# Two-layer transformer kernel: other places for V, swap, residual sum, normalisation and banks, and the transposed scores issued ahead of the scores

**Profiler page.** How to read it: one execution, slowest core, us unless ns; L and a number is a source line. 1 busy time by engine, 2 the same in 40 slices (tenths; PEclk the granted TensorE clock), 3 DMA queues, 4 the chain that set the end, 5 groups by cost and what they waited for, 6 DMA issues and landing times.

```text
span 2105.9 us, 45183 instructions
## 1 busy us (share of the span) xinstructions
PE 1850.1 (88%) x17232; PEld 1502.7 (71%) x17232; DVE 1506.2 (72%) x2613; ACT 1279.1 (61%) x2026; POOL 521.4 (25%) x425
## 2 busy tenths in 40 slices
PE   4568999989999999999998989998989898988986
PEld 4347878778777777877777877887666666666663
DVE  4546777777777777777677776676777777777774
ACT  2235666667567566666666756666666666666663
POOL 2322221222222222222122221001222222222224
PEclk9868999999999999999999999999999999999997
DMA  5344434444344344444443534444767676666762
GB/s 166 72 71 77 82 76 87 73 76 91 74 80 81 77 83 81 81 81 75 89 79 69 95 66 78 72 81 83 140 115 135 111 136 117 124 129 111 138 111 66
DMA packets 177158, 196.32 MB, mean 93 GB/s; under 512 B 21489, under 2 KB 146961, under 8 KB 176306
## 3 DMA queue, kind: packets, MB, share of 16 engines
q1 hardware_dynamic: 176946, 193.44, 48.9%
HBM read 49.60 MB, written 25.23 MB: 36 GB/s over the span
## 4 chain that ended last, share of the span: by engine, by line
PE 49%; issue 12%; DVE 11%; SPq 8%; ACT 8%; DMA 7%; POOL 5%; DVEq 0%; POOLq 0%; ACTq 0%
PE d_bank L258 10%; PE d_bank L260 8%; PE d_bank L259 8%; PE o_bank L328 7%; PE s_pair L303 7%; PE d_bank L264 6%; DMA qk_sw<-qk 6%; SPq L1369 5%; DVE mx L647 4%; PE t_pair L317 3%; POOL qk L1278 2%; ACT ath L1045 2%; DVE nmr L688 2%; DVE qk_hl L780 2%; ACT probs L1008 1%
## 5 line engine op out<-in xcount | busy, mean ns | idle before, releaser
L647 DVE TENSOR_REDUCE mx<-s_pair 128x4 f32<-128x1024 f32 x512 | 626.5, 1224 | 320.2 <-PE s_pair L303 319.9
L1008 ACT ACTIVATE probs<-t_pair 128x1024 f32<-128x1024 f32 x512 | 525.4, 1026 | 405.4 <-PE t_pair L317 403.5
L258 PE MATMUL d_bank<-nbh,wh 128*128 128x256 f32 x1024 | 306.7, 299 | 52.4 <-DVE x_mids L761 52.4
L303 PE MATMUL s_pair<-stack 48*128 48x256 f32 x2048 | 270.4, 344 | 51.7 <-DVE mx L647 30.1
L259 PE MATMUL d_bank<-nbh,wl 128*128 128x256 f32 x1024 | 293.4, 287 | 0.0
L260 PE MATMUL d_bank<-nbl,wh 128*128 128x256 f32 x1024 | 292.9, 286 | 0.0
L328 PE MATMUL o_bank<-probs,val 128*17 128x256 f32 x4096 | 288.7, 402 | 0.0
L303 PEld LDWEIGHTS s_pair<-stack 48*128 48x128 f32 x2048 | 161.3, 195 | 162.2 <-DVE mx L647 74.5
L258 PEld LDWEIGHTS d_bank<-nbh,wh 128*128 128x128 f32 x1024 | 197.5, 193 | 90.6 <-issue 86.1
L317 PE MATMUL t_pair<-stack 49*128 49x256 f32 x2048 | 214.4, 288 | 2.9 <-ACT probs L1008 2.7
L1274 POOL TENSOR_TENSOR qk_sw<-qk_sw,rope 128x512 f32<-128x512 f32 x64 | 112.1, 1752 | 409.2 <-DMA qk_sw<-qk 409.2
(11 more groups left out here) (126 smaller groups left out, 3888.3 us busy)
## 6 DMA issues: line engine op xcount, KB each, us to landing
stack<-qk_hl SPq DMA_DIRECT2D x768, 128.0 KB, 4.5
qk_sw<-qk SPq DMA_DIRECT2D x256, 64.0 KB, 2.2
x_in<-in_x SPq DMA_DIRECT2D x32, 256.0 KB, 2.7
x_res<-in_x SPq DMA_DIRECT2D x32, 256.0 KB, 3.0
mid<-x_ffn SPq DMA_DIRECT2D x32, 256.0 KB, 4.9
mid_n<-x_nrm SPq DMA_DIRECT2D x32, 256.0 KB, 4.8
x_in<-mid_n SPq DMA_DIRECT2D x32, 256.0 KB, 6.0
x_res<-mid SPq DMA_DIRECT2D x32, 256.0 KB, 4.5
```

What stands on the lines that cost most here:

```text
L258: mm(o, ah, bh, start=start and k == 0, stop=False, skip_group_check=True)
L303: last = mm(s_bank[par][:, q * S:(q + 1) * S], stack[p0:p0 + ROWS, r, sl, 0, q * P:(q + 1) * P], stack[p0:p0 + ROWS, r, sl, 1, :], start=T ...
L647: V.tensor_reduce(mx[:, half, :, s::HALF].rearrange("p q c -> p c q"), s_pair[:, :, :].rearrange("p c (q k) -> p c q k", q=TT), AX_X, ALU. ...
L1008: A(probs[:, g % 2, :, h:h + 2, :].rearrange("p k j q -> p j k q"), t_pair[:, :, :].rearrange("p c (k q) -> p c k q", k=TT), ACT.Exp, scal ...
```

**Timings so far.**

| what | value |
|---|---|
| median of 3 runs | 2107.71 us (2102.04 to 2112.26) |
| the profiled execution, own time | 2107.69 us |
| its span | 2105.9 us |
| TensorE (PE) busy | 1850.1 us, 88% |
| VectorE (DVE) busy | 1506.2 us, 72% |
| ScalarE (ACT) busy | 1279.1 us, 61% |
| GpSimd (POOL) busy | 521.4 us, 25% |
| one maximum (L647 DVE), mean of 512 | 1224 ns |
| one exponential (L1008 ACT), mean of 512 | 1026 ns |
| granted TensorE clock, 100 to 1300 us and 1480 to 2080 us | 0.96 and 0.96 of full speed |

**Reference program.**

```python
# layer 0, per sequence
nx = rmsnorm(x) * w1 * (1 + scale1) + shift1          # scale, shift from the condition
q, k, v = nx @ wq + bq, nx @ wk + bk, nx @ wv + bv
q, k = rope(q), rope(k)
attn = softmax(q k^T / 4) v                           # 16 heads
x = x + attn @ wo + bo
nx = rmsnorm(x) * w2 * (1 + scale2) + shift2
x = x + (gelu(nx @ w_gate) * (nx @ w_up)) @ w_down    # width 1024
# layer 1, per sequence
h = gamma * (layernorm(x) * g + b) + beta
attn = softmax(q k^T) / 16 v                          # no rope
h1 = attn @ Wp + bp + x
out = gamma * (layernorm(h1) * g + b) + beta + h1
```

**Patch.** In every slot `scores_t(i - 1)` is issued ahead of `scores(i)`. In the long steps: V is taken out of PSUM in slot 0, ahead of `qk_higher(i, 1)`; the second swap of a job is issued ahead of the loads; the residual sum stands in slot 4, ahead of the fifth maximum; the statistics of job i+2 stand in slot 3, `shiftN` in slot 6, `scaleN` in slot 7, and the store of the normalised rows in the next step. In the short steps: `attn_low` stands ahead of the second pair of `qk1_lower`; the bank numbers are rotated; the last normalisation is done as (x - mean) * gamma on VectorE and then times the reciprocal deviation on ScalarE, in slot 7 ahead of the exponential, in place of (x - mean) * reciprocal deviation on VectorE and times gamma on GpSimd. In both, the division by the softmax sums is one reciprocal and one product for both token tiles, over two adjacent banks.

```diff
-SHORT_BANKS = {"mB": 2, "q0": 1, "o0": 2, "o1": 0, "q1": 1, "mA": 0, "oT": 2, "V": 0, "TA": 2, "out": 0}
+SHORT_BANKS = {"mB": 0, "q0": 2, "o0": 0, "o1": 1, "q1": 2, "mA": 1, "oT": 0, "V": 1, "TA": 0, "out": 1}
...
-        d_bank = [ctx.enter_context(nc.psum_tensor(f"d_bank{k}", [P, 512], F32)) for k in range(3)]
+        d_banks = ctx.enter_context(nc.psum_tensor("d_banks", [P, 3, 512], F32))
+        d_bank = [d_banks[:, k, :] for k in range(3)]
...
             def attend(i, sl):
+                if on(i - 1):
+                    scores_t(i - 1, sl)
                 if on(i):
                     scores(i, sl)
-                if on(i - 1):
-                    scores_t(i - 1, sl)
...
+            def gainB(j):
+                wait(dve, n.gs_loaded, j - B, 16, 16)
...
                 for tt in range(TT):
-                        V.tensor_scalar(x_ffn[:, tt, :], mid_of(j)[:, tt, :], mv[1][:, tt, 0:1], rstd[1][:, tt:tt + 1],
-                                        ALU.subtract, ALU.mult).then_inc(n.scaledB, 1)
+                    V.scalar_tensor_tensor(out=x_ffn[:, tt, :], in0=mid_of(j)[:, tt, :], scalar=mv[1][:, tt, 0:1],
+                                           in1=gs[:, 0, :], op0=ALU.subtract, op1=ALU.mult).then_inc(n.scaledB, 1)
...
             def norm_o(j):
...
-                for tt in range(TT):
-                    o = bank(j, f"o{tt}")[:, :].rearrange("p (h c) -> p h c", c=32)
-                    wait(dve, n.o_turned, j, 2, tt + 1)
-                    V.reciprocal(rc[:, tt, :], o[:, :, HD]).then_inc(n.rc_made, 1)
-                    wait(dve, n.rc_made, j, 2, tt + 1)
-                    V.scalar_tensor_tensor(out=attn[:, tt, :].rearrange("p (h c) -> p h c", c=HD), in0=o[:, :, 0:HD],
...
+                first = bank_number(j, "o0")
+                o = d_banks[:, first:first + TT, :].rearrange("p t (h c) -> p (t h) c", c=32)
+                wait(dve, n.o_turned, j, 2, 2)
+                V.reciprocal(rc[:, :], o[:, :, HD]).then_inc(n.rc_made, 1)
+                wait(dve, n.rc_made, j, 1, 1)
+                V.scalar_tensor_tensor(out=attn[:, :, :].rearrange("p t (h c) -> p (t h) c", c=HD), in0=o[:, :, 0:HD],
...
@@ VectorE, long_step
                     if sl == 3:
                         if on(i - 2):
                             attn_low(i - 2)
-                        if on(i - 3, 0):
-                            gate_up(i - 3, 0)
                         if on(i - 4, 0):
                             moments(i - 4, 2, n.msN, False)
-                    if sl == 4:
-                        if on(i + 1, 1):
-                            qk1_lower(i + 1, 0)
                         if on(i + 2, 0):
                             sumsA(i + 2)
                             moments(i + 2, 0, n.msA, True)
                         if on(i - 3, 0):
+                            gate_up(i - 3, 0)
+                    if sl == 4:
+                        if on(i + 1, 1):
+                            qk1_lower(i + 1, 0)
+                        if on(i - 3, 0):
                             hid_lower(i - 3, 0)
                         if on(i + 1, 0):
                             times_cos(i + 1, 0)
-                        if on(i - 4, 0):
-                            shiftN(i - 4)
-                    if sl == 5:
                         if on(i - 2):
                             add_res(i - 2)
+                    if sl == 5:
+                        if on(i - 2, 0):
+                            sumsB(i - 2)
...
@@ VectorE, short_step
                     if sl == 5:
+                        if on(i - 2):
+                            attn_low(i - 2)
                         if on(i + 1):
                             qk1_lower(i + 1, 1)
-                        if on(i - 2):
-                            attn_low(i - 2)
                     if sl == 6 and on(i - 3):
-                        scaleB(i - 3)
+                        gainB(i - 3)
...
@@ ScalarE
+            def scale_row(j):
+                wait(act, n.scaledB, j, 2, 2)
+                wait(act, n.rstdB, j, 1, 1)
+                for tt in range(TT):
+                    A(x_ffn[:, tt, :], x_ffn[:, tt, :], ACT.Copy, scale=rstd[1][:, tt:tt + 1]).then_inc(n.scaled_row, 1)
...
@@ ScalarE, long_step
+                        if on(i):
+                            take_v(i)
...
                     if sl == 1:
                         if on(i, 0):
                             qk_higher(i, 1)
-                        if on(i):
-                            take_v(i)
...
@@ ScalarE, short_step
                     if sl == 7 and on(i + 2):
                         norm_highA(i + 2)
+                    if sl == 7 and on(i - 3):
+                        scale_row(i - 3)
                     if on(i - 1):
                         exps(i - 1, sl)
...
@@ GpSimd
             def finish_row(j):
-                wait(pool, n.scaledB, j, 2, 2)
-                G.tensor_tensor(x_ffn[:, :, :], x_ffn[:, :, :], gs[:, 0:1, :].broadcast_to([P, TT, D]),
-                                ALU.mult).then_inc(n.scaled_row, 1)
-                wait(pool, n.scaled_row, j - B, 1, 1)
+                wait(pool, n.scaled_row, j - B, 2, 2)
...
@@ SyncE, long_step
+                if on(i, 0) and i > 0:
+                    swap(i, 1)
                 if on(i + 2):
                     load_x(i + 2)
                 if on(i - 2):
                     load_res(i - 2)
-                if on(i, 0) and i > 0:
-                    swap(i, 1)
+                if on(i - 5, 0):
+                    store_norm(i - 5)
```

More of the change, by code:

```diff
@@ L169, in build_program @@
         zero = sb("zero", [P, TT])
-        rc = sb("rc", [P, TT, H])
+        rc = sb("rc", [P, TT * H])
         gs, x_out = qk_sw[:, 0], qk_sw[:, 1]
@@ L334, in o_turn @@
                 for tt in range(TT):
-                    o = take_bank(j, f"o{tt}", n.o_normed, 2 * j + tt + 1)
+                    o = take_bank(j, f"o{tt}", n.o_normed, j + 1)
                     for g in range(4):
@@ L346, in turn_attn @@
             def turn_attn(j):
-                wait(pe, n.o_normed, j, TT, TT)
+                wait(pe, n.o_normed, j, 1, 1)
                 turn_rows(take_bank(j, "oT", n.a_low, j + 1), attn, n.a_turned)
@@ L697, in scaleB @@
                 wait(dve, n.rstdB, j, 1, 1)
-                if on(j, 0):
-                    wait(dve, n.a_turned, j, 1, 1)
-                elif j == B:
+                wait(dve, n.a_turned, j, 1, 1)
+                for tt in range(TT):
+                    V.tensor_scalar(xn[:, tt, :], mid_of(j)[:, tt, :], rstd[1][:, tt:tt + 1], None,
+                                    ALU.mult).then_inc(n.scaledB, 1)
+            def gainB(j):
+                wait(dve, n.gs_loaded, j - B, 16, 16)
+                if j == B:
                     wait(dve, n.stored, B - 1, 16, 16)
@@ L734, in norm_o @@
                 wait(dve, n.a_turned, j - 1, 1, 1)
-                for tt in range(TT):
-                    o = bank(j, f"o{tt}")[:, :].rearrange("p (h c) -> p h c", c=32)
-                    wait(dve, n.o_turned, j, 2, tt + 1)
-                    V.reciprocal(rc[:, tt, :], o[:, :, HD]).then_inc(n.rc_made, 1)
-                    wait(dve, n.rc_made, j, 2, tt + 1)
-                    V.scalar_tensor_tensor(out=attn[:, tt, :].rearrange("p (h c) -> p h c", c=HD), in0=o[:, :, 0:HD],
-                                           scalar=1.0 if on(j, 0) else D ** -0.5,
-                                           in1=rc[:, tt, :].unsqueeze(2).broadcast_to([P, H, HD]),
-                                           op0=ALU.mult, op1=ALU.mult).then_inc(n.o_normed, 1)
+                first = bank_number(j, "o0")
[4 more added lines that the diff above has]
+                V.scalar_tensor_tensor(out=attn[:, :, :].rearrange("p t (h c) -> p (t h) c", c=HD), in0=o[:, :, 0:HD],
+                                       scalar=1.0 if on(j, 0) else D ** -0.5,
+                                       in1=rc[:, :].unsqueeze(2).broadcast_to([P, TT * H, HD]),
+                                       op0=ALU.mult, op1=ALU.mult).then_inc(n.o_normed, 1)
             def attn_low(j):
@@ L868, in long_step @@
                             gate_up(i - 3, 1)
-                        if on(i - 2, 0):
-                            sumsB(i - 2)
                     if sl == 6:
@@ L877, in long_step @@
                             gate_up(i - 3, 2)
+                        if on(i - 4, 0):
+                            shiftN(i - 4)
                     if sl == 7:
@@ L1147, in long_step @@
                             qk_higher(i + 1, 0)
-                        if on(i - 4, 0):
-                            scaleN(i - 4)
                         if on(i - 3, 0):
@@ L1156, in long_step @@
                     if sl == 7:
+                        if on(i - 4, 0):
+                            scaleN(i - 4)
                         if on(i - 2, 0):
@@ L1257, in rootB @@
                 wait(pool, n.scaledB, j - 1, 2, 2)
+                if on(j - 1, 1):
```

(7 more changed lines are left out.)

**After the run.** Run time went down by 5.2%.

The kernel after takes 1998.99 us (median of 4 runs, 1996.12 to 2001.84), the kernel before 2109.99 us on the same chip: a ratio of 0.9476, 95% interval 0.9440 to 0.9512. 111 us went; 74 were forecast.

What follows compares the result with a forecast made beforehand. The prediction took TensorE to carry both stages, its idle time mostly waits for banks. Long steps' 80 us plus short steps' 19 us made 99 us, cut by a quarter to 74 us: 2034 us, range 1998 to 2082.

Steps and rivals of the forecast that it cites:

- the quarter: Whole kernel: a quarter off the 99 us sum for waits reappearing behind those removed, leaving 74 us.
- TensorE sets both stages, by its waits: Both stages: TensorE is busy in 88% of the span, and most of the rest is waits for a bank.
- 31 x 2.6 = 80 us: Long steps: earlier V and residual sum save 2.6 us a step over 31 steps, 80 us.
- V leaving its bank earlier: Long steps: V leaves before ScalarE waits for rotated K and Q, so nearly all of 1.3 us a step goes.
- The residual sum was to gain 1.3 us: Long steps: passing one maximum (1.2 us) and the shift removes some 1.3 of 1.8 us a step.
- Net 31 x 0.6 = 19 us: Short steps: 1.2 us a step gained by the low half, less 0.6 us for scaling on ScalarE; 19 us net.
- The low half was put at 1.2 us a step: Short steps: passing the second K/Q remainder pair (0.87 us on VectorE) saves 0.9 to 1.6, say 1.2 us a step.
- The passes on ScalarE ahead of the last exponential: Short steps: two scaling passes near 0.40 us each and a VectorE wait, less 0.4 us slack, cost some 0.6 us.
- Transposed scores first gains or loses at most 0.2 us, I take it as zero: Order of scores: at most 0.2 us either way, since maximum and exponential cycles are about equally long; counted as zero.
- The loss named as the way to a slower kernel: Short steps: scores behind transposed scores held by loaded ScalarE, net 1.5 us a step (47 us); about 2123 us; slower chance 0.07.

**Why the prediction had the direction right and was 37 us short.**

**The main cause.** The kernel is 111 us faster (2109.99 to 1998.99 us, ratio 0.9476, interval 0.9440 to 0.9512) because TensorE no longer stands still for 1.3 to 1.9 us on average (2.7 us at the longest) before a bank whose reader is late (the residual sum, V, the low half of the attention), and because the half clock that followed many of these waits is gone with them. Undoing places one by one in the new kernel shows it: with the low half of the attention back behind its neighbour in the short steps it lost 67 us; with V, the second swap and the residual sum back together in the long steps, 59 us; with the shift of the normalisation and the residual sum back, 38 us. By the ratios to the kernel before on the same chip these are 62, 53 and 36 us. The costs in the long steps overlap and are not to be added. Two parts of the change worked the other way: with the scores first again the new kernel gained 31 us, and with the last normalisation back on VectorE and GpSimd 23 us. Of the 37 us that the forecast lacked, some 12 are in the long steps (60 after the quarter, 72 measured), 7 in the short ones (14 and 21) and 12 before the sixth load and behind the last, for which it had no term; the rest is the difference of the profiled executions (106 us) to the medians (111).

**TensorE sets both stages, by its waits: right.** All that changed the time changed a wait of TensorE. But waits are only part of it.

**"31 x 2.6 = 80 us" in the long steps: the sum was near, 72 us, for partly wrong reasons.**
- V leaving its bank earlier was to bring 1.3 us a step, 40 us. With V's place alone put back, only 10 us were lost (intervals touch). With the second swap alone put back behind the two loads it was 35 us: by the listing the swap starts the chain of rotation, higher half, lower half and feed-forward sum, and TensorE waited 0.8 us a step for the last of these. The wait for V returned in full only with both late (1.5 us a step, with the residual sum late too); with V alone late it was 0.3. The prediction did not count the swap.
- The residual sum was to gain 1.3 us by passing a 1.2 us maximum. Its place alone back cost nothing (2000.1 us): 0.7 us of wait a step came back, and most of it was waited elsewhere anyway. What mattered was the shift of the normalisation, an instruction on 128x2 elements, which took 1.24 us ahead of the sum before, beside a product on GpSimd, and 0.15 us in its new place. With shift and residual sum back the wait was 1.7 us a step and the kernel 37 us over the one with the residual sum alone back. The prediction named the shift without giving it a price.

**"Net 31 x 0.6 = 19 us" in the short steps: both terms had the right sign, the first was far too small.** The low half was put at 1.2 us a step, 37 us; with it late again the new kernel lost 62 to 67. The pair that it passes takes 0.87 us, but VectorE also stood 0.65 us before that pair (0.89 in the old kernel), so the wait shrank by 1.5 us, of which 0.7 was left in the sum of all waits. The larger part was the clock: with the low half late the granted clock of the short steps was 0.92, in the new kernel 1.00. The passes on ScalarE ahead of the last exponential were put at 0.6 us a step, 19 us lost; putting them back where they were gave 23 us. This term held.

**The clock was left out: the step that failed.** The sum priced waits by their length alone. In the old kernel TensorE waited 2.1 us for the residual sum, and right behind it the clock stood at half, 1.2 GHz: 20 matmuls in 3.0 us against 30 in the next 2.9. Such stretches fell in 13 of 31 long steps, which took 41.4 us against 39.1 for the others, and in 14 of 24 short steps, 22.2 against 20.6. These differences would give the clock 13 x 2.3 + 14 x 1.6 = 52 us of the gain. That is more than the trace allows: the half-clock time behind waits in these steps adds up to 96 us, in which at most half, 48 us, can have been lost. The new kernel has none of it there.

The steps can be added up from both causes. In the table the waits are all those of TensorE (their share of 600 or 500 us times the step), and the last column is half of the half-clock time, the most that it can have cost:

| kernel | us a step | waits | half clock, at most |
|---|---|---|---|
| long steps, before the change | 40.05 | 3.2 | 0.9 |
| long steps, after it | 37.72 | 1.4 | 0.1 |
| after, with V, swap and residual sum late | 39.56 | 2.7 | 0.5 |
| after, with shift and residual sum late | 39.03 | 2.2 | 0.7 |
| after, with the swap alone late | 38.98 | 2.5 | 0.1 |
| short steps, before the change | 21.52 | 1.9 | 1.0 |
| short steps, after it | 20.61 | 2.2 | 0.0 |
| after, with the low half late | 22.85 | 2.9 | 1.7 |

Each difference to the kernel after is the sum of the two columns within 0.3 us. In the long steps the waits give 1.8 of the 2.3 us gained, and the late swap costs 1.3 us a step with no more half clock than the kernel after (the 0.1 stands in the first of the 31 steps): there the waits count for more. In the short steps the waits are even longer in sum than before, only cut into short ones, and the gain of 0.9 us a step is of the size of the clock's 1.0.

**"A quarter is taken off for waits that reappear": the waits came, the size was wrong.** In the short steps 1.4 us a step for the exponentials reappeared, and with smaller ones they took all that the low half had freed; the clock made the gain. In the long steps 3.1 us of waits a step went and 1.4 us of others came.

**"Transposed scores first gains or loses at most 0.2 us, I take it as zero": wrong.** Done alone in the old kernel it cost 15 us (ratio 1.0067, interval 1.0034 to 1.0099); in the new one 31 us. With the transposed scores first, TensorE stops before them until the exponential is done, and the scores, whose maximum VectorE could already take, stand behind. With the scores first they are issued in that time: the waits for exponentials fell from 34.7 to 11.6 us in 500 us and those for maxima rose to only 3.0. Why the cost is larger in the new kernel was not tested; ScalarE has more to do in its short steps (350 us busy in 500 against 321), which fits. The loss named as the way to a slower kernel was thus real, but under 1 us a step.

Left open: the exact split between waits and clock, as the table gives the clock's part only as an upper bound; the 9 us before the sixth load; the new order of statistics, the merged division and the rotated banks, which were not tried alone; and the two improvements together, scores first and the old normalisation, which were not run.

**What to carry to other kernels.**

Look behind every wait of TensorE of some 2 us for the granted clock: here waits of 1.9 to 2.7 us often went with half clock, while short waits of the same sum left the clock full. Then add up a step as waits plus half of its half-clock time. Price a moved instruction by the chain that stands in front of it (a swap, an engine's own idle, a neighbour slowed by another engine), not by the length of what it passes; an item whose own wait vanishes can be worth nothing where another wait stands a little behind. Where an engine works in the order of the listing, issue first the work whose input is ready: here that was worth 31 us. Look twice before work is put on the engine that feeds the next issue, ahead of that: here two passes of 0.47 us cost 23 us.

**What the runs showed of the hardware.**

- The half clock came with waits, but not with each, nor by their length alone. In the kernel before, from 200 to 2010 us, all 28 half-clock stretches stand at a wait of TensorE of 1.87 to 2.68 us (the one of 2.11 us at 593.7, for example), and 16 other waits of that length have none. Of 25 waits for the low half, all of 1.92 us, 14 have one. No shorter wait has one (the one of 1.43 us at 834.5, for example). In the new kernel 73 short waits, 34.7 us in all, left the clock at 1.00.
- The shift of 128x2 elements took 1.24 us where it began beside a product on GpSimd, and 0.15 us otherwise. Of its 32 executions in the kernel before, 28 began while an instruction of GpSimd ran, and each of these ended 14 to 23 ns behind that instruction's end (27 took 1.23 to 1.25 us, one 0.52); the other four took 0.15 us. Timeline of the kernel before:

```profile
830.80 1.80 POOL L1274 TENSOR_TENSOR qk_sw<-qk_sw,rope 128x512 f32<-128x512 f32 x1
831.36 1.25 DVE L688 SCALAR_TENSOR_TENSOR nmr<-mvn,rstdn 128x2 f32<-128x2 f32 x1
```

  and of the kernel after:

```profile
826.24 0.15 DVE L689 SCALAR_TENSOR_TENSOR nmr<-mvn,rstdn 128x2 f32<-128x2 f32 x1
```

  In the first, it ends when the product ends (832.6). In the Trainium skill, "SBUF — State Buffer", section "Who interferes with whom", a VectorE instruction with two inputs in SBUF contends with a GpSimd instruction that reads SBUF, and whichever starts first keeps the shared port. By that, the shift, with two SBUF inputs, waits for the product; the trace agrees, with both ends at 832.6. The maxima, which read PSUM, keep their 1224 ns in both kernels.
